# Dot products of gathered rows ahead of a multiplication of weights in the second gathered step, and two products behind the search's scores

## The chip, the cores and the metric

The kernel runs on one core of one Trainium2 chip. The metric is the device time of one launch in microseconds (us), the median over runs; lower is better. Engines are called by their short names: PE (TensorE, matmuls), DVE (VectorE), ACT (ScalarE), POOL (GpSimd, here the issuer of gathers), SP (SyncE, here the issuer of plain DMAs).

## The reference

The input is 16 images cut into 16 patches each, and 16 texts of 128 tokens, width 128. The model embeds the patches, joins them with the text, runs one causal attention with a second-order Taylor feature map, and then a layer of experts in product-key form:

```python
qh = q_tok @ Wq.T + bq
sub_scores = jnp.einsum('nhcf,hcef->nhce', qh, keys)
s, idx = jax.lax.top_k(sub_scores, K)
...
best_s, best_pos = jax.lax.top_k(all_scores, K)
indices = jnp.take_along_axis(all_idx, best_pos, axis=-1)
w_down = w_down_embed[indices]
w_up = w_up_embed[indices]
x = jnp.einsum('nd,nhkd->nhk', q_tok, w_down)
x = jax.nn.gelu(x)
vals = x * jax.nn.softmax(best_s, axis=-1)
out = jnp.einsum('nhk,nhkd->nd', vals, w_up)
```

Each of the 2304 tokens picks 64 of 16384 experts (8 heads, 8 each) by a search, multiplies its vector with the picked rows of the down table, takes gelu, weighs, and adds up the picked rows of the up table.

## The kernel before, in words

**Tiles and steps.** Tokens are worked on in 18 tiles of 128: two of patches, sixteen of text. A step is the attention and the search of one tile. Texts come in groups of three; a group i has a dense step, then two gathered steps (j = 0 and j = 1). Five groups have all three, a sixth has the dense step alone, and a tail follows. The change lies in the five second gathered steps.

**Two ways through the experts.** Of a gathered tile POOL fetches the picked rows of the table one expert slot at a time (`gather`, L425: 64 indirect DMAs a tile, each 128 rows of down and up weights). They are used one group later, in quarters of 16 slots: DVE makes the dot products (`dots`, L678, 16 custom instructions and 16 reads of an accumulator), ACT takes gelu (L466), DVE multiplies by the softmax (`factors`, L686), ACT scales the up rows (`scale_up`, L474), PE adds them up (`sum_up`, L1033). Quarters are numbered 0 to 7 over the two tiles of a group. Of the dense tile nothing is gathered: DVE makes one-hot matrices (`one_hots`, L772 and L773), PE turns them into a dense matrix of weights G (`weights`, L1059), ACT copies it into `gd` (`copy_weights`, L483); PE multiplies the whole down table with the tile in 32 slices (`products`, L1074, one slice of 256 KB of the table each), ACT takes gelu of each slice (`gelu_dense`, L493), DVE multiplies `gd` by it (`weigh`, L784), and PE multiplies by the up table (`sums`, L1085). These parts are called product s, gelu s and weighing s below, s = 0 to 31.

**What sets the order.** Every engine's stream is written out by hand. A step has eight places, 0 to 7, and a table says how many parts of each kind stand at each place: `PRODUCTS` and `GELUS` for products on PE and gelus on ACT, `WEIGHED` for weighings on DVE, `HOTS` and `WEIGHTS` for the making of G. Place 2 lies behind the layer norm that makes the tile's search input (L671) on DVE, and before its transpose on PE (L1159); place 3 between that transpose and the scores of the search (L1166); place 4 behind the scores and one `sum_up` on PE, and behind the first half of the search (maxima L704, their indices L707) on DVE; places 5, 6 and 7 follow.

**What ties the streams.** Weighing 0 waits until all of G is in `gd`. Weighing s waits for gelu s. Gelu s waits for product s and, from s = 6 on, for weighing s - 6, since `act_x` has six buffers (`GELU_BUF`). Product s waits for gelu s - 2 (two PSUM banks) and for its slice of the table; the load of slice s (L313, on SP's queue) waits for product s - 8, since there are eight buffers (`WBUF`). Slices 5, 6 and 7 are loaded only once G's last chunk is made. The search waits for the scores bank by bank (4 banks). The dots of a quarter wait for its rows; the gather of two heads' rows waits until the quarter that lay in their place is summed.

In the second gathered step DVE does, behind the layer norm: `weighs(2)` (weighings 0 to 7), then the dots of quarter 7 (`dots(*three[2])`), then the search. ACT has gelus 3 to 7 at place 2, then `q2T` (L545), gelus 8 and 9, `scale_up` of quarter 6, gelu of quarter 7, gelus 10 to 19, the copies of `project` with gelus 20 to 26 among them, and at place 7 the last five gelus with the `scale_up` of quarter 7 in between.

Of the kernel before, what the change touches and what calls it, by code (L numbers as in the profile page):

```python
# [72 lines left out]
def program(nc, patches, txt, tok_w, tok_b, w_q, w_kv, w_out, wq_ffn, bq, keys, table,  # L73
            down_t, up_t, out):
    ctx = ExitStack()
    with ctx:
# [356 lines left out]

        VIA_X = range(6, 8)
        HOTS = [[2, 3, 3, 0, 2, 2, 0, 0], [3, 1, 0, 0, 0, 0, 0, 0]]
        PRODUCTS = [[0, 0, 0, 0, 0, 0, 0, 2], [0, 1, 5, 2, 10, 4, 3, 5]]
        GELUS = [0, 3, 5, 2, 10, 4, 3, 5]
        WEIGHED = [0, 0, 8, 0, 7, 6, 5, 6]
        SUM = [5, 4, 5, 0, 7, 0, 2, 9]

# [9 lines left out]
        def spread(kind, i, counts, start=0, **how):  # L450

            def at(place):
                first = start + sum(counts[:place])
                kind(i, range(first, first + counts[place]), **how)
            return at

        @block.scalar
        def _(act):
# [10 lines left out]
            def scale_up(t, q, first=0, last=CH):  # L469

                act.wait_ge(s_vals, t * QUARTERS + (q + 1))
                for k in range(q * CH + first, q * CH + last):
                    up = rows[:, k, D:2 * D]
                    ins = nc.scalar.activation(up, up, ACT.Copy, scale=vals[:, k:k + 1])  # L474
                    if k % 4 == 3:
                        ins.then_inc(s_scaled, 1)
# [10 lines left out]
            def gelu_dense(i, slices):  # L487

                for s in slices:
                    act.wait_ge(s_prod_p, i * SLICES + (s + 1))  # L490
                    if s >= GELU_BUF:
                        act.wait_ge(s_weighed, i * SLICES + (s - GELU_BUF + 1))
                    nc.scalar.activation(act_x[:, s % GELU_BUF, :], X[:, s % 2, :],  # L493
                                         ACT.Gelu_apprx_tanh).then_inc(s_gelu, 1)
# [92 lines left out]
            def gathered_step(i, j):  # L587
                f = i * GROUP + 3 + j
                front = spread(copy_weights, i, WEIGHTS[j], j * sum(WEIGHTS[0]))
                back = spread(gelu_dense, i, GELUS) if j else nothing  # L590

                def work(place):
                    front(place)
                    if j and place == 7:

                        first, each = SLICES - GELUS[7], CH // (GELUS[7] - 1)
                        for n in range(GELUS[7]):
                            gelu_dense(i, [first + n])
                            if n < GELUS[7] - 1:
                                scale_up(three[2][0], three[2][2], n * each, (n + 1) * each)  # L600
# [47 lines left out]
        def _(dve):  # L648
            count = [0]

            def link(ins):

                count[0] += 1
                ins.then_inc(s_dve, 1)
                dve.wait_ge(s_dve, count[0])

            def clear():
                dve.sem_clear(s_dve)
                count[0] = 0
# [13 lines left out]
            def dots(t, j, q):  # L673

                for k in range(q * CH, (q + 1) * CH):
                    if k % K == 0:
                        dve.wait_ge(s_rows[k // K], t * (16 * K) + 16 * K)
                    last = nc.vector.tensor_tensor_reduce(rows[:, k, 0:D], rows[:, k, 0:D], qin[:, t % QIN_BUF, :], 1.0, 0.0,  # L678
                                                          ALU.mult, ALU.add, x[:, k:k + 1])
                last.then_inc(s_x, 1)  # L680

            def factors(t, j, q):

                part = slice(q * CH, (q + 1) * CH)
                dve.wait_ge(s_g, t * QUARTERS + (q + 1))
                nc.vector.tensor_tensor(vals[:, part], g[:, part], wts[:, j, part], ALU.mult).then_inc(s_vals, 1)  # L686
# [67 lines left out]
            def softmax(f, dst):  # L754
                dve.wait_ge(s_ex, f + 1)
                link(nc.vector.tensor_reduce(sm[:], ex[:], AX_X, ALU.add))
                link(nc.vector.reciprocal(sm[:], sm[:]))
                link(nc.vector.tensor_tensor(dst.rearrange("p (h k) -> p h k", k=K), ex[:],
                                             sm[:].unsqueeze(2).to_broadcast([P, PH, K]), ALU.mult))
# [70 lines left out]
            def step(f, t, three, patch=None, dense=None, hots=nothing, weighs=nothing, ahead=None,  # L830
                     before=None, at_start=None, at_middle=None, norms=nothing):


                src = h0[:, f % H0_BUF, :]
                if three[0]:
                    dots(*three[0])
                if before is not None:

                    softmax(f - 1, wts[:, before, :])
                hots(0)  # L840
                if at_start:
                    at_start()

                dve.wait_ge(s_sq, f + 1)
                mask = (tri if patch is None else blk)[:].unsqueeze(1).to_broadcast([P, H, P])
                nc.vector.scalar_tensor_tensor(pT[:], pT[:], 1.0, mask, ALU.add, ALU.mult).then_inc(s_p, 1)
                if three[0]:
                    factors(*three[0])
                weighs(0)
                if three[1]:  # L850
                    dots(*three[1])

                dve.wait_ge(s_o_p, f + 1)
                o = B[:, 2 * P:2 * P + H * (DH + 1)].rearrange("p (h j) -> p h j", j=DH + 1)
                link(nc.vector.tensor_scalar(rden[:].unsqueeze(2), o[:, :, DH:DH + 1], 2 * EPS, None, ALU.max))
                link(nc.vector.reciprocal(rden[:], rden[:]))
                nc.vector.tensor_tensor(on, o[:, :, 0:DH], rden[:].unsqueeze(2).to_broadcast([P, H, DH]),
                                        ALU.mult).then_inc(s_on, 1)
                norms(1)
                hots(1)  # L860
                weighs(1)
                if three[1]:
                    factors(*three[1])
                j = None if t is None else t % GATHERED
                resid = h1d[:] if dense is not None else h1[:, j, :]
                if dense:
                    dve.wait_ge(s_skip, dense)
                dve.wait_ge(s_y_p, f + 1)
                nc.vector.tensor_tensor(resid, src, B[:, P:2 * P], ALU.add).then_inc(s_h1, 1)
                dve.wait_ge(s_h1, f + 1)  # L870
                layernorm(q2[:] if dense is not None else qin[:, t % QIN_BUF, :], resid, s_q2)
                hots(2)
                weighs(2)
                norms(2)
                if three[2]:
                    dots(*three[2])

                def between():
                    hots(4)
                    weighs(4)  # L880
                    if three[2]:
                        factors(*three[2])

                def middle():
                    if at_middle:
                        at_middle()
                    hots(5)
                    weighs(5)

                def later():  # L890
                    hots(6)
                    weighs(6)

                if dense is None:
                    search(f, lambda: nc.vector.tensor_copy(idx[:, j, :], best_f[:]).then_inc(s_idx, 1),
                           between, middle, later)
                else:
                    def split():

                        link(nc.vector.tensor_copy(best_p[:].rearrange("p h k -> p (h k)"), best_f[:]))  # L900
                        number_i = best_p[:].rearrange("p h k -> p (h k)").bitcast(I32)
                        nc.vector.tensor_scalar(ij[:, 0, :], number_i, E.bit_length() - 1, None, ALU.logical_shift_right)
                        link(nc.vector.tensor_scalar(ij[:, 1, :], number_i, E - 1, None, ALU.bitwise_and))
                        nc.vector.tensor_copy(lots[:, 0:2, :, :], ij[:].unsqueeze(2).to_broadcast([P, 2, 2, NK]))

                    search(f, split, between, middle, later)
                    softmax(f, wtd[:])
                    nc.vector.tensor_copy(lots[:, 2, :, :],
                                          wtd[:].unsqueeze(1).to_broadcast([P, 2, NK])).then_inc(s_lots, 1)
                if ahead:  # L910
                    patch_keys(ahead)
                hots(7)
                weighs(7)
                clear()
# [90 lines left out]
        def _(pe):  # L1005
# [190 lines left out]
            def gathered_step(i, j):  # L1196
                f = i * GROUP + 3 + j
                counts, start = WEIGHTS[j], j * sum(WEIGHTS[0])
                back = spread(products, i, PRODUCTS[j], j * sum(PRODUCTS[0]))

# [71 lines left out]
```

## Time and profile before

| what | value |
|---|---|
| median of 3 runs | 1098.57 us (1097.96 to 1100.51) |
| the profiled execution | 1103.59 us |
| its span (first to last instruction) | 1101.8 us |
| PE busy | 933.4 us, 85% |
| DVE busy | 892.6 us, 81% |
| POOL busy | 783.1 us, 71% |
| ACT busy | 555.9 us, 50% |
| mean granted TensorE clock | 0.896 of full speed |

Busy shares are averages over the whole span; no engine is at 100%, and which of them holds up the end differs from stretch to stretch. A busy share of POOL counts its gathers, not the 0.30 us between each two. The profiled execution is 5 us, 0.5%, above the median.

### The profile page before, as it was taken

What the parts mean: (1) busy time and instruction counts of PE and PEld (TensorE: products, weight loads), DVE (VectorE), ACT (ScalarE), POOL (GpSimd) and SP (SyncE); (2) the same over time, 40 slices, a digit from 0 to 9 for tenths busy, and PEclk for the clock granted to TensorE, in tenths of its full rate; (3) what the DMA queues carried; (4) which work ended last, traced back from release to release, by engine and by line L of the source; (5) the groups of instructions that cost most, each with busy time, mean ns of one, the idle gap of its engine ahead of it and who ended that gap; (6) DMA issues with size and microseconds to landing.
All of it is one profiled execution on the core that took longest, in us unless ns stands there. A gap on an engine that the chain in (4) does not pass through costs nothing.

```text
span 1101.8 us, 20965 instructions
## 1 busy us (share of the span) xinstructions
PE 933.4 (85%) x6426; PEld 718.2 (65%) x6426; DVE 892.6 (81%) x4728; ACT 555.9 (50%) x1434; POOL 783.1 (71%) x787
## 2 busy tenths in 40 slices
PE   8886657799988699998689997789997879998898
PEld 5443345568775568784568775568786557876798
DVE  2785959879888969888959888969987977977886
ACT  2113335457365547455446545546645546735684
POOL 1177777777777778776778777777777777777750
PEclk9898759699988889998879997969997969999999
DMA  2033335378755369764368774349774338876596
GB/s 96 18 108 108 103 105 156 101 255 291 237 182 158 104 226 300 236 205 151 104 193 304 240 228 148 108 139 311 260 251 147 104 101 281 283 235 215 169 354 216
DMA packets 98690, 207.46 MB, mean 188 GB/s; under 512 B 19473, under 2 KB 24338, under 8 KB 98578
## 3 DMA queue, kind: packets, MB, share of 16 engines
q0 software_dynamic: 36864, 100.71, 30.7%
q1 hardware_dynamic: 61138, 105.15, 28.0%
q8 instruction: 51, 0.84, 0.3%
q14 instruction: 61, 0.50, 0.1%
q10 hardware_dynamic: 576, 0.26, 0.1%
HBM read 204.87 MB, written 1.18 MB: 187 GB/s over the span
## 4 chain that ended last, share of the span: by engine, by line
PE 48%; DVE 28%; ACT 8%; issue 7%; POOL 4%; DMA 4%; SPq 1%; DVEq 0%; ACTq 0%
PE X L1085 16%; PE ACC L1033 10%; PE A L1059 7%; DVE gd L784 4%; POOL rows L425 4%; PE X L1074 4%; DVE stage L773 4%; DVE top_i L707 4%; DMA stage<-in_down_t 4%; ACT rows L474 3%; PE A L1166 3%; DVE stage L772 3%; DVE top L704 3%; DVE rows L678 2%; PE B L1147 2%
## 5 line engine op out<-in xcount | busy, mean ns | idle before, releaser
L425 POOL DMA_INDIRECT rows<-in_table,idx x768 | 777.9, 1013 | 274.9 <-issue 230.6
L474 ACT ACTIVATE rows<-rows,vals 128x128 f32<-128x128 f32 x768 | 234.1, 393 | 11.4 <-DVE vals L686 11.4
L1074 PE MATMUL X<-q2Td,stage 128*128 128x128 f32 x1536 | 197.1, 284 | 28.1 <-ACT stage L493 17.3
L1074 PEld LDWEIGHTS X<-q2Td,stage 128*128 128x128 f32 x1536 | 184.7, 195 | 40.1 <-issue 22.9
L1059 PE MATMUL A<-stage 64*128 64x128 f32 x1344 | 120.4, 337 | 79.0 <-issue 60.8
L678 DVE CUSTOM_DVE_ANT_0 rows<-rows,qin 128x128 f32<-128x128 f32 x768 | 167.4, 287 | 24.3 <-DMA rows<-in_table,idx 24.3
L1085 PEld LDWEIGHTS X<-stage,gd 128*128 128x128 f32 x1536 | 174.8, 192 | 4.9 <-issue 4.8
L1033 PE MATMUL ACC<-rows,ident 128*128 128x512 f32 x352 | 177.6, 647 | 0.0
L1085 PE MATMUL X<-stage,gd 128*128 128x128 f32 x1536 | 177.0, 275 | 0.0
L483 ACT COPY gd<-A 128x512 f32<-128x512 f32 x168 | 89.4, 592 | 162.8 <-PE A L1059 162.0
L1059 PEld LDWEIGHTS A<-stage 64*128 64x128 f32 x1344 | 106.3, 237 | 97.7 <-issue 75.9
L784 DVE TENSOR_TENSOR gd<-gd,stage 128x512 f32<-128x512 f32 x192 | 123.2, 692 | 51.4 <-ACT gd L483 28.4
L493 ACT ACTIVATE stage<-X 128x512 f32<-128x512 f32 x192 | 113.8, 595 | 83.9 <-PE X L1074 73.0
L773 DVE TENSOR_SCALAR stage<-number,scal 128x128 f32<-128x128 f32 x384 | 137.7, 360 | 0.0
L772 DVE TENSOR_SCALAR stage<-number,scal 128x128 f32<-128x128 f32 x384 | 113.5, 296 | 10.3 <-ACT scal L580 10.1
L1033 PEld LDWEIGHTS ACC<-rows,ident 128*128 128x128 f32 x352 | 70.6, 212 | 73.9 <-issue 70.4
L704 DVE MAX8 top<-A 128x8 f32<-128x128 f32 x288 | 61.1, 285 | 27.1 <-PE A L1166 26.6
L1166 PE MATMUL A<-mt,q2T 128*128 128x512 f32 x144 | 69.5, 628 | 11.0 <-ACT q2T L545 11.0
L707 DVE FIND_INDEX8 top_i<-top,A 128x8 uint32<-128x128 f32 x288 | 76.9, 291 | 0.0
L678 DVE DVE_READ_ACCUMULATOR2_ANT x<- 128x1 f32 x768 | 62.8, 82 | 0.0
L1011 PE MATMUL X<-ones_b 128*128 128x512 bf16 x204 | 55.9, 440 | 1.3 <-DVE ones_b L942 1.3
L1166 PEld LDWEIGHTS A<-mt,q2T 128*128 128x128 f32 x144 | 27.1, 198 | 42.2 <-issue 28.0
(151 smaller groups left out, 844.9 us busy)
## 6 DMA issues: line engine op xcount, KB each, us to landing
stage<-in_down_t SPq DMA_DIRECT2D x192, 256.0 KB, 4.9
stage<-in_up_t SPq DMA_DIRECT2D x192, 256.0 KB, 3.9
rows<-in_table,idx POOLq DMA_INDIRECT x768
h<-in_txt SPq DMA_DIRECT2D x16, 64.0 KB, 4.4
gd<-in_patches SPq DMA_DIRECT2D x1, 768.0 KB
out<-res SPq DMA_DIRECT2D x10, 64.0 KB
gd<-in_wq_ffn SPq DMA_DIRECT2D x1, 512.0 KB, 6.5
gd<-in_keys SPq DMA_DIRECT2D x1, 512.0 KB, 7.0
```

The lines of the kernel that those rows point to most:

```text
L425: nc.gpsimd.indirect_dma_start(rows[:, k, :], None, table, bass.IndirectOffsetOnAxis(ap=idx[:, j, k:k + 1], axis=0)).then_inc(s_rows[c], 16)
L474: ins = nc.scalar.activation(up, up, ACT.Copy, scale=vals[:, k:k + 1])
L678: last = nc.vector.tensor_tensor_reduce(rows[:, k, 0:D], rows[:, k, 0:D], qin[:, t % QIN_BUF, :], 1.0, 0.0, ALU.mult, ALU.add, x[:, k:k + 1])
L707: last = nc.vector.max_index(top_i[:, n // PH, n % PH, :], top[:, 0, n // PH, n % PH, :], A[:, n // 4, (n % 4) * E:(n % 4 + 1) * E])
L772: nc.vector.tensor_scalar(hot_i[:, buf, n, :], number[:], i_of, None, ALU.is_equal)
L773: last = nc.vector.tensor_scalar(hot_w[:, buf, n, :], number[:], j_of, w_of, ALU.is_equal, ALU.mult)
L784: nc.vector.tensor_tensor(part, part, act_x[:, s % GELU_BUF, :], ALU.mult).then_inc(s_weighed, 1)
L1033: last = mm(ACC[:], ident[:], rows[:, 4 * n:4 * n + 4, D:2 * D], start=n == 0, stop=n == NK // 4 - 1)
L1059: last = mm(weight_bank(s, h)[:, n * P:(n + 1) * P], hot_i[r, buf, n, :], hot_w[r, buf, n, :], start=True, stop=True)
L1074: last = mm(X[:, s % 2, n * P:(n + 1) * P], w[:, n, :], q2Td[:], start=True, stop=True)
L1085: last = mm(X[:, 0, 0:D], gd_j[:, s * SL + n, :], w[:, n, :], start=False, stop=s * SL + n == E - 1)
L1166: mm(A[:, a, :], q2T[:], mt[:, a // 2, (a % 2) * 512:(a % 2 + 1) * 512], start=True, stop=True).then_inc(s_sc_p, 1)
```

## The change

In every step, `weighs(2)` now stands behind `norms(2)` and the dots of `three[2]`. Only the second gathered step has weighings at place 2 and dots in `three[2]`, so only it is reordered on DVE. The tables move two products and two gelus of that step from place 2 to later places, 5 to 3 at place 2 and 4 to 6 at place 5; places 3 and 4 keep their counts, so that their content shifts by two slices.

```diff
-        PRODUCTS = [[0, 0, 0, 0, 0, 0, 0, 2], [0, 1, 5, 2, 10, 4, 3, 5]]
-        GELUS = [0, 3, 5, 2, 10, 4, 3, 5]
+        PRODUCTS = [[0, 0, 0, 0, 0, 0, 0, 2], [0, 1, 3, 2, 10, 6, 3, 5]]
+        GELUS = [0, 3, 3, 2, 10, 6, 3, 5]
...
                 layernorm(q2[:] if dense is not None else qin[:, t % QIN_BUF, :], resid, s_q2)
                 hots(2)
-                weighs(2)
                 norms(2)
                 if three[2]:
                     dots(*three[2])
+                weighs(2)
```

PE, the second gathered step of the first group, from G's last chunks (L1059) over the products (L1074, four matmuls each) to the scores (L1166) and the first products behind them. Before:

```order
L1059 MATMUL A<-stage 128x128 x16
L1074 MATMUL X<-q2Td,stage 128x128 x20
L1159 MATMUL B<-ident,qin 128x128
L1074 MATMUL X<-q2Td,stage 128x128 x8
L1166 MATMUL A<-mt,q2T 128x512 x4
L1033 MATMUL ACC<-rows,ident 128x512 x4
L1074 MATMUL X<-q2Td,stage 128x128 x40
L1098 MATMUL B<-ident,xn 128x128
L1074 MATMUL X<-q2Td,stage 128x128 x16
```

The same place in the change:

```order
L1059 MATMUL A<-stage 128x128 x16
L1074 MATMUL X<-q2Td,stage 128x128 x12
L1159 MATMUL B<-ident,qin 128x128
L1074 MATMUL X<-q2Td,stage 128x128 x8
L1166 MATMUL A<-mt,q2T 128x512 x4
L1033 MATMUL ACC<-rows,ident 128x512 x4
L1074 MATMUL X<-q2Td,stage 128x128 x40
L1098 MATMUL B<-ident,xn 128x128
L1074 MATMUL X<-q2Td,stage 128x128 x24
```

Products 3 to 5 instead of 3 to 7 stand ahead of the transpose L1159, and 6 and 7 instead of 8 and 9 between it and the scores; products 8 to 17 follow the sum, and 18 to 23 the transpose L1098. ACT's gelus move in the same way.

DVE, the same step, before (the pair of L678 rows stands sixteen times in a row in the program, here once):

```order
L671 TENSOR_SCALAR qin<-h,mv,y 128x128
L784 TENSOR_TENSOR gd<-gd,stage 128x512 x8
L678 ISA rows,x<-rows,qin 128x128
L678 ISA x 128x1
L704 MAX top<-A 128x8 x16
```

In the change the dots' rows come first; their last pair, and what follows:

```order
L678 ISA rows,x<-rows,qin 128x128
L678 ISA x 128x1
L784 TENSOR_TENSOR gd<-gd,stage 128x512 x8
L704 MAX top<-A 128x8 x16
L707 MAX_INDEX top_i<-top,A 128x8 x16
```

The eight weighings stand between the dots and the search now, instead of between the layer norm and the dots.

## Rows read from the trace of the kernel before

**Rows 1.** The page, shares of the chain that ended last.
```profile
PE 48%; DVE 28%; ACT 8%; issue 7%; POOL 4%; DMA 4%; SPq 1%; DVEq 0%; ACTq 0%
```

**Rows 2.** That chain in order of time, group 1 (start us, us, what).
```profile
401.47 1.17 PE X L1074 x8
...
403.99 0.20 DVE rows L678
...
430.23 0.70 DVE gd L784
...
435.05 1.13 PE X L1074 x8
```

**Rows 3.** Timeline of DVE (start us, us, what, idle before and its releaser).
```profile
391.31 0.35 DVE L671 TENSOR_SCALAR qin<-h,mv,y 128x128 f32<-128x128 f32 x1
397.17 3.98 DVE L784 TENSOR_TENSOR gd<-gd,stage 128x512 f32<-128x512 f32 x6 [5.52 <-ACT gd L483]
...
403.29 0.69 DVE L784 TENSOR_TENSOR gd<-gd,stage 128x512 f32<-128x512 f32 x1 [0.87 <-ACT stage L493]
...
407.30 3.27 DVE L704 MAX8 top<-A 128x8 f32<-128x128 f32 x16
...
414.86 4.29 DVE L784 TENSOR_TENSOR gd<-gd,stage 128x512 f32<-128x512 f32 x7
...
421.06 3.79 DVE L784 TENSOR_TENSOR gd<-gd,stage 128x512 f32<-128x512 f32 x6
```

**Rows 4.** Waits over the whole span (us in total, times, longest).
```profile
DVE gd L784 <- ACT gd L483: 28.4, 5, 6.0
...
DVE rows L678 <- DMA rows<-in_table,idx: 24.3, 5, 8.3
```

**Rows 5.** Timeline of PE, the first row of group 0, the others of group 1.
```profile
232.78 0.94 PE L1074 MATMUL X<-q2Td,stage 128*128 128x128 f32 x6 [0.82 <-DMA stage<-in_down_t]
...
401.47 1.16 PE L1074 MATMUL X<-q2Td,stage 128*128 128x128 f32 x8 [0.40 <-DMA stage<-in_down_t]
402.46 0.27 PE L1159 MATMUL B<-ident,qin 128*128 128x128 f32 x1
402.57 2.03 PE L1074 MATMUL X<-q2Td,stage 128*128 128x128 f32 x16
404.44 3.60 PE L1166 MATMUL A<-mt,q2T 128*128 128x512 f32 x8
...
411.31 9.58 PE L1074 MATMUL X<-q2Td,stage 128*128 128x128 f32 x80
```

**Rows 6.** Timeline of ACT, gelus 10, 14, 20, a copy, gelu 27.
```profile
412.40 0.60 ACT L493 ACTIVATE stage<-X 128x512 f32<-128x512 f32 x1 [2.38 <-PE X L1074]
...
416.21 0.60 ACT L493 ACTIVATE stage<-X 128x512 f32<-128x512 f32 x1 [0.42 <-PE X L1074]
...
421.93 0.60 ACT L493 ACTIVATE stage<-X 128x512 f32<-128x512 f32 x1
...
428.92 0.26 ACT L522 COPY va<-B 128x128 f32<-128x128 f32 x1
431.01 0.60 ACT L493 ACTIVATE stage<-X 128x512 f32<-128x512 f32 x1 [1.83 <-DVE gd L784]
```

**Rows 7.** Timeline of POOL, single gathers.
```profile
380.52 1.03 POOL L425 DMA_INDIRECT rows<-in_table,idx  x1 [0.30 <-issue]
...
415.15 4.85 POOL L425 DMA_INDIRECT rows<-in_table,idx  x1 [0.30 <-issue]
...
511.02 0.95 POOL L425 DMA_INDIRECT rows<-in_table,idx  x1 [2.34 <-PE ACC L1033]
...
551.05 1.03 POOL L425 DMA_INDIRECT rows<-in_table,idx  x1 [0.30 <-issue]
```

**Rows 8.** Loads of down slices (L313) issued 403 to 412, then 411 to 425 us.
```profile
DMA to landing us min/median/max: 6.8/6.8/6.8
...
DMA to landing us min/median/max: 3.8/3.9/5.3
```

**Rows 9.** Stretches: from:to, length, busy of PE, PEld, DVE, ACT, POOL, PEclk, DMA share, GB/s.
```profile
400.00:404.00 4.00, 3.60 (x30) 3.36 (x31) 2.40 (x5) 2.23 (x5) 3.09 (x4) 1.00 0.97 358
...
412.00:432.00 20.00, 18.87 (x163) 18.44 (x162) 19.73 (x79) 12.30 (x25) 16.07 (x13) 1.00 0.91 303
```

## The prediction

> **What bounds the kernel now.** I read the chain that ended last first. It runs mostly over PE and DVE, with POOL and DMA at 4% each [rows 1], so the question is which of the two holds which stretch. Then I followed that chain in time through one second gathered step, that of group 1; the four others repeat it [rows 2]. Up to product 7 (401.47) it is PE behind a slice of the table. Then it goes to DVE, which does weighing 7, the dots of quarter 7 from 403.99, the search and every weighing up to 430.23 without a gap; then over gelu 27 on ACT to the last product on PE (435.05), and on into the next step.
>
> So the 16 dots are on the path: they fill 403.98 (end of weighing 7) to 407.38, where the maxima take over [rows 3], 3.40 us. Just before, the same engine stood idle: the layer norm ends at 391.66, and weighing 0 begins at 397.17, since the last of G is copied by ACT only then, 5.52 us of idle time. This happens once in each of the five groups, 28.4 us in all [rows 4], an average of 5.7. The dots need only the layer norm's result and rows that POOL has long fetched.
>
> **The change part by part.**
>
> *Dots into the hole.* They now run from 391.7 to 395.1, 2.1 us before weighing 0 can start. Weighing 0 to 5 stay at 397.17 and on. Cost 0; the cover is the wait for G. The rows must be there: the tile's last gather ends at 381.55 [rows 7], 10 us before. The only waits for rows, five of them with 24.3 us [rows 4], lie in the patch steps, ahead of group 0. POOL's own stream and SP's queue are not touched by this part.
>
> *Search 3.40 us earlier, if the scores are there.* Before, the scores started at 404.44, behind products 8 and 9 (402.57 on, 1.87 us for both) [rows 5]. Now products 6 and 7 stand there. Product 7 still waits for its slice until 401.47 and ends at 402.5, so the scores start at 402.5. The first bank of four is done 0.9 us later, 403.4, the last at 406.1. Weighing 7 still ends at 403.98, since gelu 7 comes behind the same product. The maxima take 3.27 us for four banks, about 0.8 each, and want the last bank at 406.4. So the search starts at 403.98, and its indices end at 411.5 instead of 414.9. Without the two moved products the scores would come at 404.4 and the search would lose 1.3 us of this.
>
> *Place 4 takes half of it back.* PE goes from scores to the first product behind them in 411.31 - 404.44 = 6.87 us (scores and a sum, whose rows ACT scales two gelus earlier too). So product 8 starts at 409.4, and product 10 after 1.87 us more, at 411.2: as before. PE gains nothing here; it only passes the two products later. Gelu 8 follows its product's start by 412.40 - 411.31 = 1.1 us [rows 5, 6], so it ends at 411.1, in time for weighing 8 at 411.5. But from then on DVE (0.6 us each) outruns PE (0.95 us each), and waits between weighings. The place ends with weighing 14, which wants gelu 14: 416.21 + 0.60, less the 0.1 us of the transpose that moved into PE's wait for a slice, 416.7. Before, the seventh of the weighings from 414.86 began at 418.46. Gain left: 1.75 us.
>
> *Place 5 trims it.* Weighing 20 began at 421.06 + 3.79 - 0.69 = 424.16 [rows 3]; it wants gelu 20, done at 421.93 + 0.60 = 422.53, with the 0.1 us 422.43. Gain left: 1.63 to 1.73; I take 1.65. Gelus 18 and 19 now stand behind ACT's short copies of `project`, 0.8 us in all, which hid beside PE's pace before gelu 20 and do so again.
>
> *Into the path.* Weighing 21, at 430.23 [rows 2], then ends 1.65 us earlier, and gelu 27, which waited for it 1.83 us, starts at 429.3. ACT is free from 429.18 [rows 6]. The last five gelus with the scaling between follow at their own pace, so product 31, the sum of quarter 7 and the next step's first scores on PE, and on DVE the next dots, all come 1.65 us earlier. What follows is the chain between PE and DVE that I take to be carried along whole.
>
> *Group 0.* There product 8 waited 0.82 us for its slice [rows 5]; now it comes 7 us later and the wait goes. That step gains 1.65 like the others, though its gelus ran 1 us later.
>
> *Sum.* 5 x 1.65 = 8.3 us off. On the profiled execution 1103.6 becomes 1095.3; the median, 5.0 us lower for the same program, 1098.6 becomes **1090.3**, 0.75% less. The bounds of the unknown term per group: at least 1.3 if gelus 14 and 20 come one of ACT's waits for PE later, 0.4 us [rows 6], at most the 1.83 us that gelu 27 waited. That is 6.5 to 9.2 off, 1089.4 to 1092.1.
>
> **A rule weighed.** In the 400 to 404 stretch the core moved 358 GB/s with a DMA share of 0.97, and 303 at 0.91 while the products ran [rows 9]. Products at 0.95 us ask for 256 KB each, and gathers for 131 KB each 1.25 us, some 380 GB/s together. The buffers are full (eight slices) when the run begins, so the shortfall of 22 GB/s over ten products, 0.2 MB, is less than one slice, and I charge nothing. The Trainium skill (SBUF — State Buffer, section on the door table and the intuition that is wrong) gives about 358 GB/s for HBM to one core, and the trace agrees with it as a ceiling. By that rule as the limit of this run, the missing 0.2 MB would cost up to 0.6 us a group, and the estimate by that page would be 1093.3.
>
> **The rivals.**
>
> *Slices come late; slower.* The loads of slices 16 and 17 are issued when products 8 and 9 are done, 410.3 and 411.3 now, 6.7 us later than before. Their landing took 6.8 us at the old place, behind others [rows 8]. Product 16 starts at 409.4 + 8 x 0.95 = 417.0, so 6.7 us are there. If landings at the new place took L, PE would lose L - 6.7 in each of two rounds of eight slices; from L = 7.5 on that eats the gain. At 8.5 it is 3.6 - 1.65 = 2 us a group more than before, 1108. Against it: fourteen loads issued from 411 on landed in 3.8 to 5.3 us [rows 8], under the same window of 6.7 us between product s - 8 and product s. 7%.
>
> *Nothing reaches the path; no change.* If gelus 8 to 14 slipped by 1.7 us, DVE's lead would be gone before weighing 15: 1098.6. For it: from weighing 8 on each one hangs on the gelu just ahead. Against it: PE reaches product 10 at the same time as before, and the last gelu wait on ACT names DVE. 5%.
>
> *Gathers become the bound.* The same gather of two neighbouring groups starts at 380.52 and 551.05, 170.5 us apart, of which POOL waited 2.0 us beyond its usual 0.30 for PE's sum [rows 7]. POOL so needs 168.5, and the new period would be 168.9: only 0.4 us is left. One gather in each group lasts 4.85 us instead of 0.95 while the seven weighings of place 4 run back to back. They now have gaps of 0.3 us, so this may shrink, which helps nobody. If instead a second gather were held like this, POOL would need 172.4, 3.5 us a group more than the new period. The 10 us between last gather and dots take that up for over two groups, so some 17 - 8 = 9 us would show and cancel the gain: 1099. 3%. A milder form (POOL or place 4 takes a half), 1094, 9%.
>
> **How the numbers follow.** What a measurement of this kernel can tell from no change is 0.2%, 2.2 us. The forecast, 5 to 10 us off, has 76%; the halved gain 9%; no change 5% and 3%; slower 7%. Faster 0.85, same 0.08, slower 0.07. The range takes the bounds above, the spread of the runs, and the halved gain for the most part: 1088.0 to 1095.5.
>
> **What would show it.** DVE's 5.5 us hole before weighing 0 shrinks to 2.1, with the dots in it, and the 28.4 us wait to some 11. Search maxima follow weighing 7 at once. PE's scores start right behind product 7. New waits of DVE for gelus (L493) appear at weighings 9 to 14, near 0.3 us each. Gelu 27's wait for DVE falls from 1.8 to about 0.2. The same step of later groups moves earlier by 1.65 us a group, steadily. The prediction is wrong if PE waits for slices 16 on, if DVE waits for rows after group 0, or if a group's period does not fall though the search starts 3.4 us earlier.

## The result, and the profile after

| | median, runs | profiled execution | mean PE clock of it |
|---|---|---|---|
| before | 1099.51 us, 4 runs | 1103.59 | 0.896 |
| change | 1084.66 us, 4 runs (1082.63 to 1086.19) | 1082.63 | 0.908 |

Ratio 0.9865, 95% interval [0.9843, 0.9887]: 14.85 us off where 8.3 were forecast, and below the stated range. A second comparison (below) gave 0.9893 [0.9869, 0.9917]. The mean of the 47 runs of the kernel before that were timed beside the experiments is 1096.9 us, that of all 10 runs of the change 1084.8: 12.1 us off. (With the four runs of the table the 51 runs of before have a mean of 1097.1.)

The page of the change, the busy line of PE and the chain's shares by engine and by line:

```profile
PE 913.6 (85%) x6426; PEld 705.4 (65%) x6426; DVE 892.7 (83%) x4728; ACT 556.5 (51%) x1434; POOL 770.5 (71%) x787
...
PE 58%; DVE 20%; ACT 8%; issue 6%; POOL 4%; DMA 2%; SPq 0%; DVEq 0%
```

DVE's share of the chain that ended last fell from 28 to 20% and PE's rose from 48 to 58% [rows 1]. The work of DVE is the same, but PE's busy time fell from 933 to 914 us with the same 6426 matmuls. That is the first sign of what the forecast left out: PE's instructions themselves took less time.

Waits over the whole span, engine, line, releaser, us in total, times, longest. First a row of the kernel before, then two of the change:

```profile
DVE gd L784 <- ACT stage L493: 22.2, 40, 1.8
...
DVE gd L784 <- ACT stage L493: 25.5, 67, 1.2
...
DVE gd L784 <- ACT gd L483: 10.7, 5, 2.3
```

The hole before weighing 0 shrank from 28.4 to 10.7 us [rows 4], as the forecast said ("some 11"). In exchange weighings wait for gelus 67 times instead of 40, in all 25.5 us instead of 22.2.

DVE in the second gathered step of group 1:

```profile
385.83 0.35 DVE L671 TENSOR_SCALAR qin<-h,mv,y 128x128 f32<-128x128 f32 x1
391.86 3.14 DVE L784 TENSOR_TENSOR gd<-gd,stage 128x512 f32<-128x512 f32 x5 [2.28 <-ACT gd L483]
...
397.37 0.69 DVE L784 TENSOR_TENSOR gd<-gd,stage 128x512 f32<-128x512 f32 x1 [0.20 <-ACT stage L493]
397.98 3.26 DVE L704 MAX8 top<-A 128x8 f32<-128x128 f32 x16
405.53 1.27 DVE L784 TENSOR_TENSOR gd<-gd,stage 128x512 f32<-128x512 f32 x2
...
410.85 0.69 DVE L784 TENSOR_TENSOR gd<-gd,stage 128x512 f32<-128x512 f32 x1 [0.32 <-ACT stage L493]
...
431.00 0.69 DVE L784 TENSOR_TENSOR gd<-gd,stage 128x512 f32<-128x512 f32 x1 [0.96 <-ACT stage L493]
```

Read it from the layer norm's end, 386.18 here and 391.66 before [rows 3]; all distances below are from there. The maxima follow weighing 7 at once, 11.8 us behind it instead of 15.6. Weighing 14 ends 25.4 us behind it; before, the seven from 414.86 ended 27.5 behind it. So of 3.8 us gained at the search 2.1 are left behind place 4, where single weighings with gaps of 0.2 to 0.3 us stand instead of the run of seven. The last weighing ends at 45.5 instead of 47.3: 1.76 us off for this step, where 1.65 were forecast.

PE in the same stretch:

```profile
393.39 1.16 PE L1074 MATMUL X<-q2Td,stage 128*128 128x128 f32 x8 [0.79 <-DMA stage<-in_down_t]
394.38 0.27 PE L1159 MATMUL B<-ident,qin 128*128 128x128 f32 x1
394.65 2.05 PE L1074 MATMUL X<-q2Td,stage 128*128 128x128 f32 x16
396.54 3.60 PE L1166 MATMUL A<-mt,q2T 128*128 128x512 f32 x8
...
403.41 9.58 PE L1074 MATMUL X<-q2Td,stage 128*128 128x128 f32 x80
```

Products 6 and 7 (from 394.65) stand between transpose and scores, and the scores start right behind product 7, 10.4 us after the layer norm instead of 12.8 [rows 5]. From there to the last products PE has no idle time. ACT's gelu 27, which waited 1.83 us for DVE [rows 6], now waits for PE:

```profile
423.78 0.60 ACT L493 ACTIVATE stage<-X 128x512 f32<-128x512 f32 x1 [0.58 <-PE X L1074]
```

Now the stretches from mask to mask (the starts of L846, one in each step), which the forecast did not compare. Columns: from:to, length, busy of PE, PEclk, DMA share, GB/s. The kernel before, group 1's first gathered, second gathered and next dense step, then group 2's first gathered step:

```profile
320.58:378.16 57.58, 45.18 (x315) 0.83 0.43 128
378.16:443.60 65.44, 57.38 (x391) 0.92 0.73 237
443.60:491.39 47.79, 44.43 (x338) 1.00 0.74 238
491.39:548.69 57.30, 44.95 (x315) 0.83 0.42 126
```

The change, the same four, and the first gathered step of group 3:

```profile
317.28:372.69 55.41, 42.27 (x319) 0.87 0.44 128
372.69:436.36 63.67, 59.27 (x391) 0.89 0.74 244
436.36:484.13 47.77, 45.02 (x338) 0.99 0.73 238
484.13:540.28 56.15, 43.99 (x315) 0.83 0.45 131
652.41:707.85 55.44, 41.90 (x315) 0.88 0.44 131
```

The dense step is the same to 0.02 us. The second gathered step gained 1.8 us. But the first gathered step, in which no instruction was moved, is shorter too, by 2.2 us in group 1 and 1.2 in group 2 (0.8 and 3.3 in groups 3 and 4, whose steps took 56.3 and 58.7 us before). Its PE busy time is 1 to 3 us less for the same matmuls, and in two of the three shown its granted clock is 0.87 to 0.88 instead of 0.83. The clock has two levels, 2.4 and 1.2 GHz; a mean of 0.83 over 57.6 us is 19.6 us at the lower one, 0.88 over 55.4 us is 13.3.

### The profile page after: what moved, and what is told of

Its sections match the earlier page's. It is cut to its first block, busy times and chain, and to the rows that moved or that the text cites. A ratio compares the mean times of both kernels' runs of the same rounds, so it can differ in the third digit from the quotient of the medians.

```text
span 1080.9 us, 20965 instructions
## 1 busy us (share of the span) xinstructions
PE 913.6 (85%) x6426; PEld 705.4 (65%) x6426; DVE 892.7 (83%) x4728; ACT 556.5 (51%) x1434; POOL 770.5 (71%) x787
## 4 chain that ended last, share of the span: by engine, by line
PE 58%; DVE 20%; ACT 8%; issue 6%; POOL 4%; DMA 2%; SPq 0%; DVEq 0%
PE X L1085 15%; PE X L1074 14%; PE ACC L1033 10%; PE A L1059 6%; DVE stage L773 4%; ACT rows L474 4%; POOL rows L425 4%; PE A L1166 4%; DVE stage L772 4%; DVE top_i L707 2%; DVE rows L678 2%; DVE top L704 2%; DMA stage<-in_down_t 2%; ACT gd L483 2%; PE B L1147 2%
## 5 line engine op out<-in xcount | busy, mean ns | idle before, releaser
L425 POOL DMA_INDIRECT rows<-in_table,idx x768 | 765.3, 997 | 269.6 <-issue 232.5
L1074 PE MATMUL X<-q2Td,stage 128*128 128x128 f32 x1536 | 195.1, 284 | 22.6 <-ACT stage L493 16.3
L1074 PEld LDWEIGHTS X<-q2Td,stage 128*128 128x128 f32 x1536 | 184.6, 195 | 32.7 <-issue 21.1
L1059 PE MATMUL A<-stage 64*128 64x128 f32 x1344 | 120.5, 337 | 80.8 <-issue 61.1
L678 DVE CUSTOM_DVE_ANT_0 rows<-rows,qin 128x128 f32<-128x128 f32 x768 | 166.9, 283 | 25.5 <-DMA rows<-in_table,idx 25.5
L1033 PE MATMUL ACC<-rows,ident 128*128 128x512 f32 x352 | 175.2, 639 | 0.0
L1059 PEld LDWEIGHTS A<-stage 64*128 64x128 f32 x1344 | 105.9, 236 | 100.0 <-issue 76.4
L784 DVE TENSOR_TENSOR gd<-gd,stage 128x512 f32<-128x512 f32 x192 | 125.6, 691 | 37.6 <-ACT stage L493 25.5
L772 DVE TENSOR_SCALAR stage<-number,scal 128x128 f32<-128x128 f32 x384 | 114.5, 299 | 10.4 <-ACT scal L580 10.2
L1166 PE MATMUL A<-mt,q2T 128*128 128x512 f32 x144 | 66.1, 602 | 10.9 <-ACT q2T L545 10.9
L678 DVE DVE_READ_ACCUMULATOR2_ANT x<- 128x1 f32 x768 | 60.3, 79 | 0.0
L1011 PE MATMUL X<-ones_b 128*128 128x512 bf16 x204 | 53.7, 427 | 1.3 <-DVE ones_b L942 1.3
L1166 PEld LDWEIGHTS A<-mt,q2T 128*128 128x128 f32 x144 | 25.9, 190 | 39.9 <-issue 25.8
```

Of the source, the lines that this page charges most:

```text
L425: nc.gpsimd.indirect_dma_start(rows[:, k, :], None, table, bass.IndirectOffsetOnAxis(ap=idx[:, j, k:k + 1], axis=0)).then_inc(s_rows[c], 16)
L772: nc.vector.tensor_scalar(hot_i[:, buf, n, :], number[:], i_of, None, ALU.is_equal)
L784: nc.vector.tensor_tensor(part, part, act_x[:, s % GELU_BUF, :], ALU.mult).then_inc(s_weighed, 1)
L1033: last = mm(ACC[:], ident[:], rows[:, 4 * n:4 * n + 4, D:2 * D], start=n == 0, stop=n == NK // 4 - 1)
L1059: last = mm(weight_bank(s, h)[:, n * P:(n + 1) * P], hot_i[r, buf, n, :], hot_w[r, buf, n, :], start=True, stop=True)
L1074: last = mm(X[:, s % 2, n * P:(n + 1) * P], w[:, n, :], q2Td[:], start=True, stop=True)
```

## The experiments

Four explanations were put to the test. **H**: the hole in DVE's stream gives its 8 us, as forecast, and nothing else is owed to the edits. **P**: the order of the products gives the rest. **C**: the rest is PE's clock in the first gathered step, which any shortening of the group can bring. **E**: the edits shorten that step in some other way. The dummies are matmuls whose result nobody reads.

| kernel | median us, runs | ratio, interval | mean clock over its runs | first gathered step | second |
|---|---|---|---|---|---|
| before | 1096.8, 47 | | 0.901 | 57.5, 57.3 | 66.3, 65.2 |
| change, second time | 1085.8, 6 | 0.9893 [0.9869, 0.9917] | 0.907 | 55.8 | 64.4 |
| dots only | 1088.6, 8 | 0.9932 [0.9906, 0.9958] | 0.908 | 56.2 | 64.1 |
| dots only, second time | 1091.0, 5 | 0.9942 [0.9930, 0.9955] | 0.906 | 57.0 | 65.0 |
| tables only | 1096.6, 12 | 1.0010 [0.9992, 1.0028] | 0.900 | 57.0 | 65.4 |
| change + 3 dummies | 1087.7, 6 | 0.9914 [0.9894, 0.9934] | 0.911 | 56.1 | 64.3 |
| change + 7 dummies | 1097.9, 12 | 1.0006 [0.9991, 1.0022] | 0.899 | 57.5 | 65.6 |
| change + 7 in one group | 1089.0, 6 | 0.9931 [0.9908, 0.9955] | 0.904 | 55.9 | 64.5 |
| before, half the dots | 1091.5, 6 | 0.9945 [0.9930, 0.9960] | 0.905 | 57.2 | 64.6 |
| before + fills | 1090.6, 6 | 0.9941 [0.9920, 0.9962] | 0.939 | 58.2 | 64.0 |
| change + fills | 1084.1, 6 | 0.9877 [0.9845, 0.9909] | 0.944 | 56.7 | 63.0 |
| change + fewer fills | 1086.2, 6 | 0.9897 [0.9881, 0.9912] | 0.923 | 57.9 | 64.6 |

Ratios are to the kernel before, run on the same chip. Steps are means over one profile of each kernel (before: two), from mask to mask, the first gathered step over groups 1 to 4 (group 0 comes out of the patches and is 66 to 68 us long), the second over all five. The change's first profile has 55.6 and 63.9.

**Dots only.** The move of `weighs(2)` without the tables.

```diff
-                weighs(2)
                 norms(2)
                 if three[2]:
                     dots(*three[2])
+                weighs(2)
```

> Only the dots go ahead of the weighings on DVE; the tables are those of before, so products 8 and 9 stay ahead of the scores. The change measured 14.8 us off where 8.3 were forecast. Theory H (the hole alone, as in the prediction: 1.65 us per group, set by gelus 14 and 20, which come at the same time with either table): about 8 us off by itself, and the search starts 2.1 us earlier instead of 3.4. Theory P (the order of PE's products gives what the forecast missed): 6 to 8 us off and no more, and the whole change keeps its 15. Theory C (the rest came from PE being granted half its clock for a shorter time, which any shortening of the step may bring): 8 to 15 us off, with the half clock stretches fewer than before.

7.5 us off (interval 4.6 to 10.3), which fits H and C and the lower part of P. The first row below is DVE, the second PE, group 1:

```profile
399.68 3.47 DVE L704 MAX8 top<-A 128x8 f32<-128x128 f32 x16 [1.56 <-PE A L1166]
```

```profile
398.51 3.60 PE L1166 MATMUL A<-mt,q2T 128*128 128x512 f32 x8
```

The search waits 1.56 us for the scores, which come behind products 8 and 9. It starts 13.2 us behind the layer norm's end (386.44), between the 15.6 of before and the 11.8 of the change, as the forecast's step on the moved products says.

**Tables only.** `PRODUCTS` and `GELUS` of the change, DVE's order of before.

> Only the two tables are changed; the weighings stay ahead of the dots. Scores start 1.9 us earlier, but DVE still makes the dots until then. Theory H: no change, within 0.2%. Theory P: 4 to 7 us off. Theory C: no change unless the half clock stretches of PE become fewer.

No change: while DVE has the dots in hand, earlier scores help nobody. P falls in the sense that the tables would give something by themselves.

**The change again.** 

> The change itself once more, timed beside the others on one chip. If the 14.8 us are the program's own and not a matter of one chip's clock, 13 to 16 us off again. Under theory C its runs should spread, and the shorter ones should have the higher mean granted clock.

11.7 us off by ratio, less than the 13 to 16 that were expected (the interval is 9.1 to 14.4). The part on C came true: the runs spread over 6 us, with 1081.41 at a clock of 0.918 and 1087.48 at 0.899.

**Before again.** 

> The kernel before, profiled a second time. Theories H and P: the same stretches as in the first profile, the first gathered step of group 1 57.6 us long from mask to mask, of group 4 58.7. Theory C: the gathered steps differ by 1 to 3 us between two profiles of the same program, at the places where PE has the half clock.

This profiled execution took 1096.85 us, 6.7 us less than the first one of the same program. The first gathered steps of groups 1 to 4:

```profile
318.56:375.53 56.97, 43.46 (x313) 0.85 0.43 129
488.44:546.43 57.99, 46.05 (x315) 0.80 0.43 127
660.12:717.16 57.04, 43.49 (x313) 0.85 0.43 127
830.94:888.14 57.20, 44.75 (x315) 0.83 0.37 110
```

One is 1 us longer than the others at 0.80 instead of 0.85. None reaches 55.4 us or 0.88. Group 4's is 57.20 us long instead of the 58.7 of the first profile: differences of 1 to 2 us at this place belong to the unchanged program too, as C said.

**Fills.** Dummy matmuls where PE is idle in both gathered steps, in before and in the change. The edit, shortened. The wait for `s_hot` was there before and now stands behind the dummies; that for `s_wgt` is new. The later, smaller fill has fewer dummies in each place:

```diff
+        CHUNK_FILLS, PRODUCT_FILL, SCORE_FILL = {2: 10, 10: 6, 12: 7}, 9, 4
...
+                    idle_fill(weight_bank(s, 0), CHUNK_FILLS.get(s, 0) if i < GROUPS - 1 else 0)
+                    pe.wait_ge(s_hot, i * CHUNKS + (s + 1))
...
+                    if s == 2:
+                        pe.wait_ge(s_wgt, i * CHUNKS + 13)
+                        idle_fill(A[:, 0, :], PRODUCT_FILL if i < GROUPS - 1 else 0)
...
+                    idle_fill(A[:, 0, :], SCORE_FILL if between else 0)
```

> The kernel before with dummy matmuls (112 columns, some 0.25 us each at the full clock) in PE's idle times of the two gathered steps, so that PE loses its full clock less often. The first gathered step, mask to mask, was 57.4 us in two profiles of the kernel before (groups 1 to 4) and 55.7 in two of the change, with 17 to 23 against mostly 13.7 us of half clock in it, though nothing in that step was edited. Theory C (this 1.7 us a group is PE's clock): with the idle times filled the step comes to 55.5 or less, and the kernel is 5 to 12 us faster than before. Theory E (the edits make that step shorter in some other way, for example by when the gathers and loads stand): the step stays near 57.

> The changed kernel with the same dummy matmuls. Theory C: the first gathered step is as long as in the kernel before with fills, and the two kernels with fills differ by 8 us, the 1.65 us a group of the hole alone. Theory E: they differ by 12 to 15 us, like the two kernels without fills.

The clock rose to 0.94 in both. The two kernels with fills differ by 0.9877 / 0.9941 = 0.9936, 7 us, near C's 8; the two intervals together leave some 3 to 11, below E's 12 to 15. Before gained 6.5 us by the fills, the change at most 1 to 2. Two parts of C failed: the first gathered step did not come to 55.5, and it is not as long in the change (56.7 us on average) as in before (58.2). Before with fills, then the change with fills, group 1's two gathered steps:

```profile
316.99:374.43 57.44, 50.16 (x369) 0.88 0.43 128
374.43:440.18 65.75, 60.08 (x405) 0.92 0.72 237
```

```profile
317.14:374.08 56.94, 45.73 (x369) 0.97 0.43 127
374.08:436.51 62.43, 58.49 (x405) 0.95 0.74 247
```

At 0.97 the step is still 56.9 us. DVE waits for gathered rows in it, which it does not do in the change without fills. Its row, and the first gathered step of group 3 of the same profile, which has no such wait:

```profile
320.97 0.29 DVE L679 CUSTOM_DVE_ANT_0 rows<-rows,qin 128x128 f32<-128x128 f32 x1 [0.82 <-DMA rows<-in_table,idx]
...
653.12:708.57 55.45, 45.78 (x369) 0.97 0.44 128
```

Such waits, 0.8 to 2.8 us, stand in seven of the eight first gathered steps (groups 1 to 4) of the two profiles with fills, and the eighth is this one of 55.45 us. That the dummies also stand in PE's queue in front of matmuls that others wait for, and cost part of what the clock gives, is my reading and was not tested by itself.

> The changed kernel with fewer dummy matmuls in the idle times (7, 3 and 6 ahead of chunks 2, 10 and 12, 5 ahead of product 2, 2 ahead of the scores). With the larger fill PE had less half clock, but first gathered steps of 57 us, as the dummies stood in the way of the attention's matmuls. Theory C: 2 to 6 us faster than the change if the fills now fit, and not slower; Theory E: as with the larger fill, no difference from the change.

The smaller fill is no faster than the change (1086.2 and 1085.8): C's 2 to 6 us did not come. Its profile, of a run of 1095.1 us, has first gathered steps of 57.8 to 58.1 us, without waits for rows. Filling PE is no version to keep.

**Delays.** Dummies ahead of place 4's products, where PE has no idle time, in the changed kernel: 7, 3, and 7 in group 0 alone.

```diff
+                    if j and place == 4:
+                        fill_b(7)
```

> The changed kernel with 7 dummy matmuls (some 1.7 us) on PE ahead of the products of place 4 in the second gathered step, where PE has no idle time. This makes the group about as long as before the change again, without undoing it. Theory C, with the sense that the first gathered step's clock depends on when the step comes and so on the length of a group: that step goes back to 57 us, and the time to about that of the kernel before (1095). Theory E: the first gathered step stays at 55.7, and the time is 8 us above the change (1094 or less, 5 x 1.7 = 8.5 us).

12 us above the change, and so the time of before, to 0.2%. E had 1094 or less. The second gathered step is 1.4 us longer; the rest is in the first one, groups 1 to 3:

```profile
318.83:376.45 57.62, 45.30 (x315) 0.83 0.43 126
489.35:547.35 58.00, 45.99 (x313) 0.80 0.41 120
660.35:717.56 57.21, 44.84 (x315) 0.83 0.42 124
```

Its lengths and clocks are those of the kernel before, with the order and the tables of the change. E falls: the shorter first gathered step does not belong to the edits as such.

> The same with 3 dummy matmuls, some 0.75 us a group. Every theory: 3 to 4 us above the change if the first gathered step keeps its length. Theory C: more (up to 12) if that step loses its clock already here, less if the other steps' clock comes out better; Theory E: 3.7 us and the first gathered step at 55.7.

2 us above the change, where 3 to 4 were expected. Three of four first gathered steps stay at 55.3 to 55.6, one has 0.80 of the clock and 58.0 us.

> The changed kernel with the 7 dummy matmuls (1.7 us) in the second gathered step of group 0 alone. If the length of every group is what counts (theory C as the runs so far have it), the first gathered steps of groups 2 to 4 keep their 55.4 and the time is 2 to 4 us above the change, near 1087 to 1088. If it is where the steps stand once and for all, the later groups lose too: up to 1094.

3.2 us above the change by the medians, 4.2 by the ratios, with runs from 1084.8 to 1093.8. In its profile group 1's step, the next after the delay, has 57.6 us, and groups 2 to 4 have 55.4, as C's "length of every group" says.

**Half the dots.** The kernel before, with quarter 7's dots for 8 of 16 slots (the other 8 products stay unmade).

```diff
-                for k in range(q * CH, (q + 1) * CH):
+                for k in [k for k in range(q * CH, (q + 1) * CH) if k % K < count // 2]:
```

> The order and tables of the kernel before, but quarter 7's dots are made for 8 of its 16 expert slots only (the other 8 columns keep old numbers), so DVE has some 1.7 us less on its path in each second gathered step. Theory C (a group shorter by 1.7 us, by whatever means, gives PE its full clock for longer in the first gathered step, which returns as much again): second gathered step some 1.6 us shorter, first gathered step at 55.7 instead of 57.4, 11 to 15 us off in all. Theory E (the shorter first gathered step is owed to the new order): 7 to 9 us off, and that step stays at 57.4.

6 us off by ratio (4.4 to 7.7), against C's 11 to 15 and E's 7 to 9: C's number failed here. The second gathered steps are 1.1 us shorter, and five times that is nearly all of it; the first ones go from 55.3 to 58.3 us, on average 57.2 as before. So a shorter group does not by itself bring the higher clock. But one first gathered step, that of group 2, has the short length and the higher clock of the change, with the order and the tables of before:

```profile
489.99:545.30 55.31, 41.82 (x315) 0.88 0.44 128
```

> The dots moved alone, once more. It came out 7.5 us faster than before, the whole change 11.7, with the same second gathered steps (64.1 and 64.2 us on average) and one long first gathered step (58.0) in its profile. Theory H with C (the tables give nothing themselves): 7 to 12 us off, overlapping the change. If the tables give the difference: 7 to 8 us off again, and first gathered steps of 56 or more.

6.4 us off. With the dots moved the tables are worth another 4 to 5 us, though alone they are worth nothing. H, which gave them nothing in either case, is wrong there. In the two profiles of dots only the second gathered steps average 64.6 us against 64.2, and the first gathered steps 56.6 against 55.7, with single ones at 57 to 58: 0.4 x 5 and 0.9 x 4, 5.6 us.

**All runs together.** Within every kernel the time falls as the mean granted clock of the run rises. One straight line of time over clock for eight kernels (before, change, dots, tables, three delays, half dots; 112 runs), with a level for each, has a slope of 4.7 us for 0.01 of clock (error 0.4). At equal clock the change stands 8.6 us (error 0.6) below before, and dots only 4.1; the difference of the mean clocks, 0.9080 - 0.9007, makes up 3.5 of the 12.1. This is an estimate, since the clock of a run also depends on how long PE waits in it.

**First gathered steps one by one.** The eleven profiles without fills have 44 such steps in groups 1 to 4. By the clock's record in the traces, PE was at the lower level for 13.1 to 14.5 us in 17 of them, and these 17 are 55.2 to 55.7 us long; in the 27 others it was there for 15.7 to 23.7 us, and they are 56.1 to 58.7 us long. The short ones are 6 of 8 in the change, 3 of 4 with 3 dummies, 3 of 4 with 7 dummies in one group, 4 of 8 in dots only, 1 of 4 in half the dots, and none of 16 in before, tables only and 7 dummies in every group. So the length goes with the clock and not with the kernel. The clock is not all of it: in two of the long steps (57.9 and 58.0 us, in dots only and half the dots) PE is busy for 41.9 and 42.6 us, much as in the short ones, and there DVE waits 0.9 and 1.0 us for gathered rows. Before and the change have no such wait behind the patch steps.

## Why the prediction was wrong

*What bounds the kernel, dots into the hole:* right. The wait before weighing 0 went from 28.4 to 10.7 us, and DVE never waited for those rows.

*Search 3.40 us earlier:* the mechanism is right, 3.8 us. The 0.4 us more came from product 7, which no longer waited for its slice.

*Place 4, place 5, group 0:* the mechanism is right (in group 0 product 8 no longer waits for its slice); 2.1 us were left where 1.75 and 1.65 were forecast. Gelu 27 came to wait for PE instead of DVE, which the forecast did not see (it expected 0.2 us of waiting for DVE), and 1.76 us were left. Over the step from mask to mask, two profiles of each, the gain is 65.8 - 64.2 = 1.6 us, five times 8.0 us: the forecast's sum.

*The rule weighed:* 0.6 us a group for the missing bandwidth did not show. Loads issued from 403 to 425 us in the change landed more slowly than before [rows 8], but inside the 6.7 us at hand, and PE waited for none of them:

```profile
DMA to landing us min/median/max: 5.2/5.6/5.9
```

So that rival, late slices, came within 0.8 us of its start, which is nearer than the 3.8 to 5.3 us before let one think, and did not happen. The rival of the gathers did not come either, but the forecast's numbers for it did not hold: it put POOL's need at 168.5 us a group and said that a shorter long gather "helps nobody", while groups 1 to 4 of the change take 166.8 to 168.3 us from mask to mask, with no wait of POOL beyond 0.3 us in them. That they fit goes with the end of the long gather: two gathers took 1.83 and 1.27 us at place 4 where one had 4.85 [rows 7]:

```profile
405.79 1.83 POOL L425 DMA_INDIRECT rows<-in_table,idx  x1 [0.30 <-issue]
...
409.19 1.27 POOL L425 DMA_INDIRECT rows<-in_table,idx  x1 [0.30 <-issue]
```

*The step that failed* is the one that closes the path: "What follows is the chain between PE and DVE that I take to be carried along whole". It took the granted clock of the kernel before for a constant of the other steps. The dense steps of groups 1 to 4 were carried along whole, to 0.05 us. The first gathered steps, in which PE waits longest and falls to the half clock, came out 1.7 us shorter on average, 6.7 us over four groups in the profiles. Over all runs it is less: the two profiled executions of before average 1100.2 us, 3.3 above the mean of its runs, those of the change 1084.6, as its runs do, so that 12.1 - 8.0, some 4 us, is the better estimate. That the clock goes with it is shown by the busy times and PEclk of the same matmuls, and by the 44 steps. That the step follows the time given back, and not the edits as such, is shown by the delay of 7 dummies, which restores length, clock and total, and by the short step in half the dots, which has the order of before. The forecast's sum, 8 us, was met in the step that it worked out; the change in the other steps, which it put at nothing without a reason, is what was missing from it. A second misjudgment is smaller: the forecast let the moved products count for nothing in the sum, since gelus 14 and 20 come at the same time; by measurement they carry 4 to 5 of the 12 us, once the dots are moved.

*What stays open:* why a group shorter by 1.6 us meets the higher clock so often, and one shorter by 1.1 or 1.2 us (half the dots, dots only) only sometimes. What decides in a given group how long PE stays at the lower clock was not isolated. Nor was it separated whether the tables act by the clock, by giving the scores room when a slice is late, or by the gathers: dots only keeps the long gather (4.0 to 4.9 us in every group), and there, not in the change, DVE waits for gathered rows after group 0, 0.2 to 1.0 us in three places of one profile and 0.9 us in one of the other.

## What to carry to other kernels

Look for an engine's wait with independent work of the same engine standing behind it; here 16 dot products of 3.4 us in all fitted a hole of 5.5 us, and the work behind them, which another engine paces, took half of that gain back. Compare steps that an edit does not touch as well: a PE that waits often runs part of them at half its clock, and here a change of 1.6 us in one step came with as much in another, in either direction. So profile both kernels twice before a difference of a few us is put down to the edit.

## What the runs showed of the hardware

On one chip 19 runs of the kernel before took 1091.8 to 1100.5 us, at mean granted clocks of 0.911 and 0.899: the time of an unchanged program moved by 0.8%, and PE's clock with it.

The mean clock is no aim by itself. Fills raised it from 0.907 to 0.944 and left the time of the change where it was (1085.8 and 1084.1), while they gave the kernel before 6.5 us.

POOL's long gather (4.85 us instead of 0.95) comes with the run of seven weighings without gaps at place 4: in the seven profiles that have this run one gather in every group took 4.0 to 5.1 us, and in the seven in which DVE waits between these weighings (in the change for 0.2 to 0.3 us each) no gather at that place took over 2.0 us. The Trainium skill (SBUF — State Buffer, section Who interferes with whom) says that a DVE instruction with two inputs in SBUF contends with a GpSimd instruction that reads SBUF, and that whoever comes second waits for the whole instruction. A weighing has two such inputs. Whether an indirect gather counts as an instruction that reads SBUF no run here shows; if it does, it would be held up at place 5 as at place 4. The trace agrees for the run of seven, and not for the run of six from 421.06 [rows 3], beside which single gathers took 0.94 to 1.02 us.
